# Six layer norms: from whole passes over sixteen batches to chunks of four, with the attention fronts taken in turn with the chunks

**Profiler page.** The page is one execution under the profiler, slowest core; times in us unless marked ns, Lnnn a source line. Parts: engine busy times, 40 slices in busy tenths (PEclk is TensorE's granted clock), DMA queues, the critical chain, the costliest instruction groups (busy, mean ns, idle before and its releaser), DMA issues. The chain is left out here.

```text
span 916.7 us, 14046 instructions
## 1 busy us (share of the span) xinstructions
PE 550.1 (60%) x4863; PEld 289.6 (32%) x4884; DVE 628.5 (69%) x2084; ACT 405.1 (44%) x838; POOL 136.7 (15%) x209
## 2 busy tenths in 40 slices
PE   3798100000000359999994447999699997699364
PEld 2355100000000253334363123666543332255312
DVE  5787699999999862332216774777557888354687
ACT  3442234544444203122310535666458886476343
POOL 6700000000000000000000002000109997101000
PEclk9898655555555579999965567999779999699755
DMA  2002720000000120000000000000100000000001
GB/s 71 0 1 77 242 58 1 0 1 0 1 0 1 65 74 1 1 0 1 1 1 0 0 1 1 4 5 5 47 1 1 1 1 1 1 3 1 1 0 46
DMA packets 19543, 16.37 MB, mean 18 GB/s; under 512 B 4434, under 2 KB 16658, under 8 KB 18962
## 3 DMA queue, kind: packets, MB, share of 16 engines
q1 hardware_dynamic: 19474, 15.49, 5.8%
HBM read 10.24 MB, written 5.24 MB: 17 GB/s over the span
## 5 line engine op out<-in xcount | busy, mean ns | idle before, releaser
L610 ACT ACTIVATE r_decayed<-r_hist,gb 128x64 f32<-128x64 f32 x256 | 75.4, 340 | 117.4 <-DVE r_hist L736 116.8
L792 PE MATMUL ps<-ident,xn 128*128 128x128 f32 x16 | 3.6, 420 | 200.5 <-PEq L568 200.5
L833 PE MATMUL ps<-bandmask,identb 128*128 128x512 bf16 x335 | 96.7, 381 | 2.1 <-issue 1.4
L1006 DVE TENSOR_TENSOR x_gs<-x_state,x_gate 128x16 f32<-128x16 f32 x127 | 23.5, 185 | 95.7 <-ACT x_state L961 95.6
L961 ACT ACTIVATE x_state<-ps 128x16 f32<-128x16 f32 x128 | 23.5, 183 | 104.7 <-PE ps L919 97.1
L792 PEld LDWEIGHTS ps<-ident,xn 128*128 128x128 f32 x16 | 3.3, 224 | 200.6 <-issue 200.6
L919 PEld LDWEIGHTS ps<-x_gs,WT 128*128 128x128 f32 x254 | 40.9, 201 | 65.0 <-DVE x_gs L1006 63.0
L919 PE MATMUL ps<-x_gs,WT 128*128 128x16 f32 x254 | 52.9, 284 | 5.5 <-DVE x_gs L1006 0.6
L1913 DVE TENSOR_REDUCE tops<-ps 128x8 f32<-128x1024 f32 x32 | 39.2, 1225 | 18.1 <-PE ps L1799 18.1
L722 DVE TENSOR_TENSOR r_prod<-r_hist,r_kbt 128x72 f32<-128x72 f32 x256 | 47.3, 226 | 0.1
L1892 POOL TENSOR_TENSOR t_halves<-t_e 128x512 f32<-128x512 f32 x32 | 40.5, 1266 | 36.5 <-ACT t_e L1863 36.3
(11 more groups left out here) (400 smaller groups left out, 1417.4 us busy)
## 6 DMA issues: line engine op xcount, KB each, us to landing
qkv_dram<-f_qkv SPq DMA_DIRECT2D x3, 1024.0 KB, 6.4
heads_k<-qkv_dram SPq DMA_DIRECT2D x1, 1024.0 KB, 7.8
heads_v<-qkv_dram SPq DMA_DIRECT2D x1, 1024.0 KB, 8.9
heads_q<-qkv_dram SPq DMA_DIRECT2D x1, 1024.0 KB, 5.5
o_dram<-heads_q SPq DMA_DIRECT2D x1, 1024.0 KB, 4.5
out_dram<-x_res SPq DMA_DIRECT2D x4, 256.0 KB, 2.3
x_raw<-in_L_ffn_w_dram SPq DMA_DIRECT2D x2, 256.0 KB, 2.7
ctrl_W<-in_L_attn_ctrl_W_dram SPq DMA_DIRECT2D x1, 272.0 KB, 3.2
```

The lines of the kernel that those rows point to most:

```text
L610: nc.scalar.activation(decayed[:, h, :, :], hist[:, t, h, :, 0:HD], ACT.Copy, scale=gam[:, h, t:t + 1]).then_inc(s["decayed"], 1)
L833: nc.tensor.matmul(out, K.identb[:, :], K.bandmask[:, :, :].rearrange("p a k -> p (a k)"), start=True, stop=True, skip_group_check=True)
```

**Old kernel.**

- median of 3 runs: 915.98 us (914.25 to 922.11)
- the profiled execution: its time, its span: 919.39 us, 916.7 us
- mean granted TensorE clock: 0.765 of full speed
- busy: VectorE, TensorE, ScalarE, GpSimd: 628.5, 550.1, 405.1, 136.7 us
- the six norms start at (first bn_stats): 8.96, 333.45, 491.53, 540.45, 647.95, 859.00 us
- one chunk's copy of the transposed x by ScalarE (L100): 0.60 us
- VectorE's wait before its first rotary operation (L486, at 37.63 us): 4.59 us, ended by GpSimd (sinT, L323)
- ScalarE's table load for the Sqrt: first norm, last norm: 11.47 and 860.48 us, each 1.28 us long

**Task.**

```python
x = x + _L0_attn_ref(_layernorm(x, axis=-1), ...)            # scan + gated delta rule
x = x + _L0_xattn_ref(_layernorm(x, axis=-1), ctx_1024, ctx_1024, ...)
x = x + _L0_ffn_ref(_layernorm(x, axis=-1), ...)             # quantised by a global maximum
x = x + _L1_attn_ref(_layernorm(x, axis=-1), Wq, Wk, Wv, Wo) # banded attention
x = x + _L1_xattn_ref(_layernorm(x, axis=-1), ctx_1024, ctx_1024, Wq, bq, Wk, bk, ...)
x = x + _L1_ffn_ref(_layernorm(x, axis=-1), ...)             # quantised by a global maximum
```

**Patch.** A norm runs by chunks of four batches: statistics of chunk c, then the normalising of chunk c - 1, with a Sqrt and a reciprocal per chunk. In the attention fronts the transposes, the query projection of the chunk before and the key projection of the one before that alternate on TensorE; ScalarE's order alternates the Sqrt of chunk c, the copy of chunk c - 2, and the evacuations of the queries and keys of chunk c - 3. Keys get a semaphore of their own.

```diff
--- before.py
+++ after.py
@@ -67,7 +67,7 @@
 
 
 def ln_signals(sem, name):
-    return {k: sem(f"{name}_{k}") for k in ("stats", "std", "rstd", "norm", "transposed", "ready")}
+    return {k: sem(f"{name}_{k}") for k in ("stats", "moments", "std", "rstd", "norm", "transposed", "ready")}
 
 
 
@@ -76,36 +76,64 @@
 
 def ln_vector(nc, dve, K, L):
 
-    for b in range(B):
-        nc.vector.bn_stats(K.ln_st[:, b, :], K.x[:, b, :]).then_inc(L["stats"], 1)
-    dve.wait_ge(L["stats"], B)
-    for b in range(B):
-        nc.vector.bn_aggr(K.ln_mv[:, b, :], K.ln_st[:, b, :]).then_inc(L["stats"], 1)
-    dve.wait_ge(L["std"], 1)
-    nc.vector.reciprocal(K.ln_rs[:, 1, :], K.ln_rs[:, 0, :]).then_inc(L["rstd"], 1)
-    dve.wait_ge(L["rstd"], 1)
-    for b in range(B):
-        nc.vector.tensor_scalar(K.xn[:, b, :], K.x[:, b, :], K.ln_mv[:, b, 0:1], K.ln_rs[:, 1, b:b + 1],
-                                ALU.subtract, ALU.mult).then_inc(L["norm"], 1)
-
-
-def ln_scalar_std(nc, act, K, L):
-    act.wait_ge(L["stats"], 2 * B)
-    nc.scalar.activation(K.ln_rs[:, 0, :], K.ln_mv[:, :, 1], ACT.Sqrt, bias=K.eps5[:, 0:1]).then_inc(L["std"], 1)
-
-
-def ln_scalar_evacuate(nc, act, K, L):
-    for c in range(NC):
-        act.wait_ge(L["transposed"], c + 1)
-        nc.scalar.activation(K.xnT[:, c * CT:(c + 1) * CT], K.bank[c][:, :], ACT.Copy).then_inc(L["ready"], 1)
+    V = nc.vector
+
+    def statistics(c):
+        for b in range(BC * c, BC * (c + 1)):
+            V.bn_stats(K.ln_st[:, b, :], K.x[:, b, :]).then_inc(L["stats"], 1)
+        dve.wait_ge(L["stats"], BC * (c + 1))
+        for b in range(BC * c, BC * (c + 1)):
+            V.bn_aggr(K.ln_mv[:, b, :], K.ln_st[:, b, :]).then_inc(L["moments"], 1)
+
+    def normalise(c):
+        batches = slice(BC * c, BC * (c + 1))
+        dve.wait_ge(L["std"], c + 1)
+        V.reciprocal(K.ln_rs[:, 1, batches], K.ln_rs[:, 0, batches]).then_inc(L["rstd"], 1)
+        dve.wait_ge(L["rstd"], c + 1)
+        for b in range(BC * c, BC * (c + 1)):
+            V.tensor_scalar(K.xn[:, b, :], K.x[:, b, :], K.ln_mv[:, b, 0:1], K.ln_rs[:, 1, b:b + 1],
+                            ALU.subtract, ALU.mult).then_inc(L["norm"], 1)
+    for c in range(NC + 1):
+        if c < NC:
+            statistics(c)
+        if c:
+            normalise(c - 1)
+
+
+def ln_std(nc, act, K, L, c):
+    batches = slice(BC * c, BC * (c + 1))
+    act.wait_ge(L["moments"], BC * (c + 1))
+    nc.scalar.activation(K.ln_rs[:, 0, batches], K.ln_mv[:, batches, 1], ACT.Sqrt, bias=K.eps5[:, 0:1]).then_inc(L["std"], 1)
+
+
+def ln_evacuate(nc, act, K, L, c):
+    act.wait_ge(L["transposed"], c + 1)
+    nc.scalar.activation(K.xnT[:, c * CT:(c + 1) * CT], K.bank[c][:, :], ACT.Copy).then_inc(L["ready"], 1)
+
+
+def ln_scalar(nc, act, K, L):
+
+    for c in range(NC + 2):
+        if c < NC:
+            ln_std(nc, act, K, L, c)
+        if c >= 2:
+            ln_evacuate(nc, act, K, L, c - 2)
+
+
+def ln_transposes(nc, pe, K, L, c):
+    pe.wait_ge(L["norm"], BC * (c + 1))
+    for j in range(BC):
+        last = nc.tensor.transpose(K.bank[c][:, j * S:(j + 1) * S], K.xn[:, c * BC + j, :], K.ident[:, :])
+    last.then_inc(L["transposed"], 1)
 
 
 def ln_tensor(nc, pe, K, L):
     for c in range(NC):
-        pe.wait_ge(L["norm"], BC * (c + 1))
-        for j in range(BC):
-            last = nc.tensor.transpose(K.bank[c][:, j * S:(j + 1) * S], K.xn[:, c * BC + j, :], K.ident[:, :])
-        last.then_inc(L["transposed"], 1)
+        ln_transposes(nc, pe, K, L, c)
+
+
+
+
 
 
 def constants_block(nc, ctx, scan0, layer0, K, A, sem):
@@ -410,8 +438,7 @@
                 nc.scalar.activation(C["abs"], C["decay_log"], ACT.Exp).then_inc(s["trig"], 1)
                 act.wait_ge(s["trig"], 4)
                 nc.scalar.activation(C["retain"], C["abs"], ACT.Exp, scale=-1.0).then_inc(s["trig"], 1)
-                ln_scalar_std(nc, act, K, L)
-                ln_scalar_evacuate(nc, act, K, L)
+                ln_scalar(nc, act, K, L)
                 act.wait_ge(s["rot"], 3)
                 for i in range(3):
                     for c in range(NC):
@@ -1119,7 +1145,8 @@
 
             @block.scalar
             def _(act):
-                ln_scalar_std(nc, act, K, L)
+                for c in range(NC):
+                    ln_std(nc, act, K, L, c)
                 for c in range(NC):
                     act.wait_ge(s["xq_t"], c + 1)
                     nc.scalar.activation(xqT[:, c * CT:(c + 1) * CT], bankb[c][:, 0:CT], ACT.Copy).then_inc(s["xqT"], 1)
@@ -1213,7 +1240,7 @@
 
 
     L = ln_signals(sem, name + "ln")
-    names = ("ctx_loaded", "ctx_t", "ctxT", "qk_mm", "q", "k_act", "k_dve", "sums", "k_sum", "v_mm", "v",
+    names = ("ctx_loaded", "ctx_t", "ctxT", "qk_mm", "k_mm", "q", "k_act", "k_dve", "sums", "k_sum", "v_mm", "v",
              "k_whole", "blank")
     s = {n: sem(name + n) for n in names}
     with ExitStack() as tmp:
@@ -1241,24 +1268,30 @@
 
             @block.tensor
             def _(pe):
-                ln_tensor(nc, pe, K, L)
-                if from_ctx:
-
-                    pe.wait_ge(s["ctx_loaded"], 16)
-                    for c in range(NC):
-                        for j in range(BC):
-                            last = nc.tensor.transpose(K.bank[4 + c][:, j * S:(j + 1) * S], ctok[:, c * BC + j, :],
-                                                       K.ident[:, :])
-                        last.then_inc(s["ctx_t"], 1)
                 kv_src = ctxT if from_ctx else K.xnT
-                for c in range(NC):
-                    pe.wait_ge(L["ready"], c + 1)
-                    nc.tensor.matmul(K.bank[c][:, :], K.wt[weights[0]], K.xnT[:, cols(c)],
-                                     start=True, stop=True).then_inc(s["qk_mm"], 1)
+
+                def key(c):
                     if from_ctx:
                         pe.wait_ge(s["ctxT"], c + 1)
                     nc.tensor.matmul(K.bank[4 + c][:, :], K.wt[weights[1]], kv_src[:, cols(c)],
-                                     start=True, stop=True).then_inc(s["qk_mm"], 1)
+                                     start=True, stop=True).then_inc(s["k_mm"], 1)
+                for c in range(NC + 2):
+                    if c < NC:
+                        ln_transposes(nc, pe, K, L, c)
+                    if c == 1 and from_ctx:
+
+                        pe.wait_ge(s["ctx_loaded"], 16)
+                        for i in range(NC):
+                            for j in range(BC):
+                                last = nc.tensor.transpose(K.bank[4 + i][:, j * S:(j + 1) * S], ctok[:, i * BC + j, :],
+                                                           K.ident[:, :])
+                            last.then_inc(s["ctx_t"], 1)
+                    if 0 < c <= NC:
+                        pe.wait_ge(L["ready"], c)
+                        nc.tensor.matmul(K.bank[c - 1][:, :], K.wt[weights[0]], K.xnT[:, cols(c - 1)],
+                                         start=True, stop=True).then_inc(s["qk_mm"], 1)
+                    if c >= 2:
+                        key(c - 2)
                 for b in range(B) if from_ctx else ():
                     if b % BC == 0:
                         pe.wait_ge(s["q"], b // BC + 1)
@@ -1271,23 +1304,36 @@
 
             @block.scalar
             def _(act):
-                ln_scalar_std(nc, act, K, L)
-                ln_scalar_evacuate(nc, act, K, L)
-                if from_ctx:
-                    for c in range(NC):
-                        act.wait_ge(s["ctx_t"], c + 1)
-                        nc.scalar.activation(ctxT[:, cols(c)], K.bank[4 + c][:, :], ACT.Copy).then_inc(s["ctxT"], 1)
-                for c in range(NC):
-                    act.wait_ge(s["qk_mm"], 2 * c + 1)
+                def query_out(c):
+                    act.wait_ge(s["qk_mm"], c + 1)
                     nc.scalar.activation(K.qT[:, cols(c)], K.bank[c][:, :], ACT.Identity,
                                          bias=K.col_at[biases[0]] if biases else 0.0).then_inc(s["q"], 1)
-                    act.wait_ge(s["qk_mm"], 2 * c + 2)
+
+                def key_out(c):
+                    act.wait_ge(s["k_mm"], c + 1)
                     for m in range(2):
                         nc.scalar.activation(K.k4[:, m, cols(c)], K.bank[4 + c][:, :], ACT.Identity, scale=K.quarter[:, m:m + 1],
                                              bias=kb[:, m:m + 1] if biases else 0.0).then_inc(s["k_act"], 1)
                     if from_ctx:
                         nc.scalar.activation(K.kT[:, cols(c)], K.bank[4 + c][:, :], ACT.Identity,
                                              bias=K.col_at[biases[1]]).then_inc(s["k_whole"], 1)
+
+                def context_out(c):
+                    act.wait_ge(s["ctx_t"], c + 1)
+                    nc.scalar.activation(ctxT[:, cols(c)], K.bank[4 + c][:, :], ACT.Copy).then_inc(s["ctxT"], 1)
+                for c in range(NC + 2):
+                    if c < NC:
```

(11 more changed lines are left out.)

**Estimate beforehand.** It took each norm as bound by VectorE in its own block. Losses of 1.5 us (norms 2 and 3), 1.5 (norm 6), 4.2 (self front) and 3.5 (cross front) summed to 10.7, so 926.7 us; forecast 926.5, range 919 to 933.

**After the run.** Slower: a run takes 1.7% more time than it did.

| | before | changed |
|---|---|---|
| median of 4 runs each | 918.86 us (914.25 to 922.11) | 933.9 us (929.24 to 938.67) |
| ratio to the kernel before, 95% interval | | 1.0168 (1.0093 to 1.0243) |
| the profiled execution: time, span | 919.39, 916.7 us | 938.67, 936.8 us |
| mean granted TensorE clock | 0.765 | 0.76 |

What follows compares the result with a forecast made beforehand.

Steps and rivals of the forecast that it cites:

- The ring and its turn: Self attention's front: key matmul to evacuation 1.06 us, evacuation 1.26, copy 0.6, query matmul 0.86; about 3.9 us per chunk, against 1.7.
- the front's loss: Self attention's front: VectorE's last keys done near 564.4 us instead of 560.2, a loss of 4.2 us.
- The price of the cross attention's front: Cross attention's front: values' projection starts some 4.5 us later; loss of 2 to 4.5 us, say 3.5.
- the tail: End of the cross attention's front, at 679.33 us before; the front's loss depends on the clock TensorE is granted there.
- norms 2 and 3: Second and third norms: the last chunk is normed about 0.7 us later, about 1.5 us together.
- norm 6: Sixth norm: Sqrt table loaded only at 861.76 us, when VectorE already wants the first root; about 1.5 us lost.
- Norm 1: First norm: ends over 2 us later, but the 4.59 us wait for GpSimd covers it.
- The way to a faster kernel: Both fronts: early transposes and queries put the waits inside time now lost, saving 2 us each; 912 us.

**Why the prediction was wrong in size and right in direction.**

The prediction said slower, 926.5 us with a range of 919 to 933; its sum was 10.7 us on top of 915.98, so 926.7. Measured were 933.9 us, 15.0 us more than before and 0.9 us outside the range. Of the 7.2 us between that sum and the measurement, 2.9 lie in the kernel before, which came to 918.86 us over four executions where the prediction had 915.98 from three; 4.3 lie in the price of the change. The interval of the ratio leaves 8.5 to 22.3 us for the change, so the total alone doesn't show that the sum was too small. The profiles of the cross attention's front do.

**The main cause.** In the fronts of the two attentions of layer 1, which transpose the normed x by chunks and project queries and keys from it, ScalarE's new order puts the copy of transposed chunk c + 2 out of PSUM behind the key evacuations of chunk c. TensorE needs that copy for its next query matmul, and its next key matmul stands behind that query. ScalarE and TensorE thus wait for each other once per chunk, in a ring; a turn of it is the time from one key matmul to the next. With only ScalarE's copies moved ahead of the query and key evacuations, and everything else of the change kept, the kernel took 919.1 us, a ratio of 0.9999 (0.9981 to 1.0016) to the kernel before: the loss of 1.68% was gone. With the norms alone put back to whole passes and the fronts' new orders kept, it took 936.7 us, so the loss was all there (1.0174). The Trainium skill (TensorE: Matmul & The Clock Gate, its table of specifications) calls ScalarE's queue a strict FIFO; the trace agrees: in the cross attention's front of the changed kernel the transposes of chunk 2 were done by 670 us, and their copy started at 673.60, after all key evacuations of chunk 0.

**The ring and its turn: right.** The prediction put a turn in the self attention's front at 3.9 us; the trace has 3.82 (key matmuls at 553.35 and 557.17, with the next turn as long). It put the front's loss at 4.2 us; the profile has 3.5.

**The price of the cross attention's front: the step that failed.** The prediction gave this front 3.5 us, "2 to 4.5": with turns of 4.6 us the projection of the values, which stands behind the last key matmul, would start some 4.5 us later. The profile has 9.9 (41.59 us against 31.68), two other profiles with the same order 41.4 and 38.5. The values' projection started 8.0 us later (27.53 us into the front instead of 19.52; 7.7 and 8.0 in the two others), and took 14.06 us instead of 12.16. The turn of 4.6 us is what the ring takes only at full clock. In the waits of the ring TensorE was busy 1.83 of 4 us, the granted clock then went to 0.50, a key matmul pair took 1.9 us instead of 1.02, and the next turn took 6.4 us. With the waits filled by 19 matmuls whose results nobody uses, and the ring left as it was, the clock stayed at 1.00 in the ring, both turns took 4.59 us, the values' projection started 4.9 us later than in the kernel before, and the front took 34.7 us, 3.0 over before. So the forecast fits the ring at full clock. What it missed is the half clock, which added 2.8 to 3.1 us in the ring. The prediction named the clock only for the tail and put no price on it in the ring.

The rest of the 9.9 us lies in the values' projection behind the ring. It took 11.0 to 14.2 us with the ring and 10.3 with the waits filled, but also 9.6 to 12.2 us in the four profiles without the ring. In the kernel before the clock fell there as well, to 0.50 after about 673 us, though TensorE had been busy without a pause for 16 us. How much of this part the ring causes isn't shown.

**The norms: right, and somewhat cheaper.** The prediction gave 0.7 us each for norms 2 and 3; both ended at 9.71 to 9.73 us instead of 9.24 or 9.25, so 0.5; a reciprocal for one chunk takes 0.14 to 0.18 us and not the 0.25 of the sum. For norm 6 it gave 1.5; the norm took 10.48 us instead of 9.24, so 1.2, with VectorE waiting for the first root behind the table load:

```profile
880.15 1.28 ACT L106 ACT_TABLE_LOAD   x1
...
881.78 0.18 DVE L91 RECIPROCAL ln_rs<-ln_rs 128x4 f32<-128x4 f32 x1 [0.65 <-ACT ln_rs L106]
```

Of norm 6's loss the stretch up to the kernel's end shows 0.4 us in this profile (58.13 against 57.70) and 0.6 to 1.0 in the five others with chunked norms. Norm 1 ended 2.2 us later, as the prediction said, and VectorE's wait for GpSimd covered it: the wait shrank from 4.59 to 2.52 us, and the operation behind it started at 37.67 us instead of 37.63.

**The way to a faster kernel: not in this change, and barely beside it.** The early first chunk can be used once the ring is broken, but with the copies first the kernel only came level with the one before (0.9999). The self attention's front then took 21.02 us against 20.05 and was held by ScalarE's evacuations, which ran from 554.33 to 561.01 us without a pause. The cross attention's took 30.69 us against 31.68 and was held by TensorE, busy without a pause up to the last matmul of the values at 690.19 us.

**What stays open.** Putting the fronts' orders back as a whole left the kernel 0.55% above before, moving the copies alone left nothing. The fronts' profiles explain 2.6 us of that 5.8 us difference (21.65 and 32.62 us against 21.02 and 30.69); the rest wasn't located for certain. A single profile each has 2.0 us more with the old orders between norms 3 and 4, in the same code (51.45 against 49.41 us, at a granted clock of 0.57 against 0.62). The fronts' shares don't add up either: with the cross attention's front alone put back the kernel took 924.8 us, with the self attention's alone 929.1, and with both 924.9, so 9.1, 4.8 and 9.0 us come back. Nor does the 3.6 us that the unchanged banded attention lost in the changed kernel's profile belong to the change for certain: it took 88.4 to 91.3 us behind an interleaved self front and 87.5 to 90.5 behind the old order (without the profile of the kernel with the copies ahead).

**What to carry to other kernels.**

When two in-order engines are interleaved by hand, write down for each operation which one stands ahead of it on the other engine, and walk once around: an evacuation that releases more matmuls belongs ahead of evacuations that only finish results. Price such a ring at TensorE's low clock as well, since the clock can fall in the waits it makes; here that put the work behind the ring 8.0 us later instead of 4.9. Chunking a norm brings its first piece out early and its last one later; it pays only where the engine behind it is not already full.

**What the runs showed of the hardware.**

- Filling waits with useless matmuls made the cross front shorter, from 38.5 to 41.6 us down to 34.7.
- TensorE's granted clock fell from 1.00 to 0.50 in the values' projection of the kernel before although the engine had been busy for 16 of 16 us. Idle time is not the only thing that goes before such a fall.
- The banded attention, 2384 matmuls of unchanged code, took 87.5 to 91.3 us in seven profiles of eight and 97.7 in the eighth. Its first 30 us ran at a granted clock of 0.56 in two of the seven (91.1 and 91.3 us) and 0.72 in five (87.5 to 90.5). Some us of a single profile's difference can lie in a stretch that nobody touched.
- In the cross front the chunked norm ended at 10.18 us instead of 9.71. Two normalising operations, started at 660.37 and 660.6 us while GpSimd's memset of a 128x4096 tile ran (657.75 to 661.27 us), took 975 and 780 ns instead of 342, and both ended about when the memset did (661.35 and 661.4 us). The next two took 328 and 333 ns, though the DMA engines were as busy as before (share 1.03), so it is the memset and not the DMA load of that stretch that held them up. bn_stats under the same memset took its usual time (0.84 us for four). With the norms whole the normalising starts after the memset, and the norm took 9.25 us.

```profile
657.75 3.52 POOL L1266 MEMSET tops<- 128x4096 f32 x1 [85.22 <-POOLq L1417]
...
660.37 1.54 DVE L94 TENSOR_SCALAR xn<-x_res,ln_mv,ln_rs 128x128 f32<-128x128 f32 x4
```
